# Sharing the block transfers between two queues, with three buffers of turned media, in a perceiver kernel

### What does this kernel compute?

```python
def _L0_xattn_ref(x, latents, key_padding_mask, kv_gate, gamma_media, beta_media, gamma_lat, beta_lat, Wq, Wk, Wv, Wout):
    x = layernorm(x, gamma_media, beta_media)
    latents = layernorm(latents, gamma_lat, beta_lat)
    kv = jnp.concatenate((x, latents * kv_gate), axis=1)
    q = (latents @ Wq).reshape(b, n, HEADS, DIM_HEAD)
    k = (kv @ Wk).reshape(b, f + n, HEADS, DIM_HEAD)
    v = (kv @ Wv).reshape(b, f + n, HEADS, DIM_HEAD)
    sim = jnp.einsum('bqhd,bkhd->bhqk', q * SCALE, k)
    ...
    attn = jax.nn.softmax(sim, axis=-1)
    out = jnp.einsum('bhqk,bkhd->bqhd', attn, v).reshape(b, n, HEADS * DIM_HEAD)
    return out @ Wout
...
x = x + _L0_xattn_ref(ctx_1024, _layernorm(x, axis=-1), mask_BxS2_bk0, ...)
x = x + _L0_attn_ref(_layernorm(x, axis=-1))      # self-attention over the 64 latents of a batch
x = x + _L0_ffn_ref(_layernorm(x, axis=-1), ...)  # shared expert + top 2 of 8 experts
```

### What was edited?

Each set of 16 block transfers is cut in two: SyncE sends the blocks of the lower two row groups, GpSimd those of the upper two, with a semaphore for each half, for media and probabilities alike. The six-slot ring becomes three buffers of three tiles; two lie in `probs`, the third in `pack`, which holds the probability pairs at other times. On VectorE the statistics of the next batch's media come later in the scores and earlier behind them, `u_lo` and `q_lo` change places with media tiles, and ScalarE's order follows. In the setup the latents' two normalisations are folded into one, with gamma and beta applied by columns on ScalarE after the transpose, and the product of queries comes between the halves of the latent keys. The diff, cut:

```diff
-    TURN = ONE_DMA * NB * NB
+    TURN = ONE_DMA * NB * NB // 2
...
-        xturn = probs[:].rearrange("p a b -> p (a b)")[:, 0:RING * D].rearrange("p (s c t j) -> p s c t j", s=RING, c=NB, t=DT)
+        xturn = [probs[:].rearrange("p a b -> p (a b)")[:, i * 3 * D:(i + 1) * 3 * D] for i in range(2)] + [pack[:, 0:3 * D]]
...
+        def turned(g):
+            n = len(GROUPS[g])
+            return xturn[g % 3][:, 0:n * D].rearrange("p (c s t j) -> p c s t j", c=NB, s=n, t=DT)
...
-        def send_media(queue, b, g):
+        LOWER, UPPER = range(0, NB // 2), range(NB // 2, NB)
...
+        def send_media(queue, ready, b, g, groups):
             k, n = GROUPS[g][0], len(GROUPS[g])
             queue.wait_ge(s_tx, MT * b + k + n)
-            s = turn_slot(k)
-            for a in range(NB):
+            for a in groups:
                 m = n if GROUPS[g][-1] < FULL or a < REMB else n - 1
                 for c in range(NB):
                     queue.dma_start(xT[Q * c:Q * c + Q, a, k:k + m, :, :].rearrange("p k t j -> p k (t j)"),
-                                 xturn[Q * a:Q * a + Q, s:s + m, c, :, :].rearrange("p s t j -> p s (t j)")).then_inc(s_xt[g], ONE_DMA)
+                                    turned(g)[Q * a:Q * a + Q, c, 0:m, :, :].rearrange("p s t j -> p s (t j)")).then_inc(ready[g], ONE_DMA)
+
+        def send_probs(queue, ready, b, t, groups):
+            queue.wait_ge(s_tp, NT * b + t + 1)
+            if b > 0:
+                queue.wait_ge(s_v, 2 * (b - 1) + t // 2 + 1)
+            elif t == 0:
+                queue.wait_ge(s_lp, 2 * NT)
+            elif t == 2:
+                queue.wait_ge(s_wvl, 1)
+            for a in groups:
+                for c in range(NB):
+                    queue.dma_start(pT[t // 2][Q * c:Q * c + Q, t % 2, a, :, :], pturn[Q * a:Q * a + Q, c, :, :]).then_inc(ready[t], ONE_DMA)
 
         @block.sync
         def _(sp):
@@ -221,29 +238,17 @@
                 else:
                     sp.dma_start(slots[0:REM32, row_slot(0, FULL), :], ctx_rows[FULL * P:FULL * P + REM32, :]).then_inc(s_x0[g], 16)
 
-            def send_probs(b, t):
-                sp.wait_ge(s_tp, NT * b + t + 1)
-                if b > 0:
-                    sp.wait_ge(s_v, 2 * (b - 1) + t // 2 + 1)
-                elif t == 0:
-                    sp.wait_ge(s_kp, NT)
-                elif t == 2:
-                    sp.wait_ge(s_wvl, 1)
-                for a in range(NB):
-                    for c in range(NB):
-                        sp.dma_start(pT[t // 2][Q * c:Q * c + Q, t % 2, a, :, :], pturn[Q * a:Q * a + Q, c, :, :]).then_inc(s_pt[t], ONE_DMA)
...
-            for g in range(0, len(GROUPS), 2):
-                send_media(sp, 0, g)
+            for g in range(len(GROUPS)):
+                send_media(sp, s_xt, 0, g, LOWER)
...
                 for t in range(NT):
-                    send_probs(b, t)
+                    send_probs(sp, s_pt, b, t, LOWER)
                 if b < B - 1:
                     sp.wait_ge(s_sim, NC * NT * (b + 1))
-                    for g in range(0, len(GROUPS), 2):
-                        send_media(sp, b + 1, g)
+                    for g in range(len(GROUPS)):
+                        send_media(sp, s_xt, b + 1, g, LOWER)
...
             pool.memset(mask_u8[:], 1).then_inc(s_zero, 1)
-            pool.wait_ge(s_id, 5)
-            pool.wait_ge(s_cst, 2)
-
-            def latent_rstd(n):
-                pool.wait_ge(s_lst, 3 * (n + 1))
-                pool.tensor_tensor(lrstd[:], lmv[:, :, 1], half[:, 0:TT], ALU.pow).then_inc(s_lrs, 1)
+            pool.memset(pack[:], 0.0).then_inc(s_zero, 1)
+            pool.wait_ge(s_id, 7)
 
             def media_rstd(b, part):
                 ks = slice(PARTS[part][0], PARTS[part][-1] + 1)
@@ -299,23 +301,31 @@
                                                   head_of[:, i:i + 1], None, ALU.mult)
                 last.then_inc(s_qn, 1)
 
-            latent_rstd(0)
-            latent_rstd(1)
+            pool.wait_ge(s_lst, 3)
+            pool.tensor_tensor(lrstd[:], lmv[:, :, 1], half[:, 0:TT], ALU.pow).then_inc(s_lrs, 1)
             media_rstd(0, 0)
-            pool.memset(pack[:], 0.0).then_inc(s_zero, 1)
             media_rstd(0, 1)
-            send_media(pool, 0, 1)
-            pool.wait_ge(s_qtl, NT)
+            for g in range(2):
+                send_media(pool, s_xu, 0, g, UPPER)
+            pool.wait_ge(s_lpl, NT)
             queries(0)
-            send_media(pool, 0, 3)
-            for b in range(B - 1):
-                pool.wait_ge(s_sf, NC * NT * b + NC)
-                queries(b + 1)
-                media_rstd(b + 1, 0)
-                media_rstd(b + 1, 1)
-                pool.wait_ge(s_sim, NC * NT * (b + 1))
-                send_media(pool, b + 1, 1)
-                send_media(pool, b + 1, 3)
+            for g in range(2, len(GROUPS)):
+                send_media(pool, s_xu, 0, g, UPPER)
+            for b in range(B):
...
+            for b in range(B):
+                send_probs(pool, s_pu, b, 0, UPPER)
+                if b < B - 1:
+                    pool.wait_ge(s_sf, NC * NT * b + NC)
+                    queries(b + 1)
+                send_probs(pool, s_pu, b, 1, UPPER)
+                send_probs(pool, s_pu, b, 2, UPPER)
+                if b < B - 1:
+                    media_rstd(b + 1, 0)
+                    media_rstd(b + 1, 1)
+                send_probs(pool, s_pu, b, 3, UPPER)
+                if b < B - 1:
+                    pool.wait_ge(s_sim, NC * NT * (b + 1))
+                    for g in range(len(GROUPS)):
+                        send_media(pool, s_xu, b + 1, g, UPPER)
 
         @block.scalar
...
                     act.wait_ge(s_tp, n)
                 else:
                     act.wait_ge(s_zero, 2)
+                if t == 0:
+                    act.wait_ge(s_xt[2], TURN * (b + 1))
+                    act.wait_ge(s_xu[2], TURN * (b + 1))
                 copy(pack16[:, 0:KP, 1], probs[:, t % 2, 0:KP], rinv[:, t:t + 1])
                 for i in range(2):
...
+            act.wait_ge(s_col, 2)
+            for dt in range(DT):
+                act.wait_ge(s_ltp, dt + 1)
+                act.activation(latT[:, dt, :], [*pu, *pv][dt][:], ACT.Identity, bias=bl_col[:, dt:dt + 1], scale=gl_col[:, dt:dt + 1]).then_inc(s_lth, 1)
+                act.activation(latT2[:, dt, :], [*pu, *pv][dt][:], ACT.Identity, bias=blg_col[:, dt:dt + 1], scale=glg_col[:, dt:dt + 1]).then_inc(s_lth, 1)
...
-            copy(wk[0][:], wkc, WEIGHT_SCALE).then_inc(s_wkh, 1)
-            for k in range(2):
+            copy(wk[0][:], wkc, WEIGHT_SCALE).then_inc(s_wkc, 1)
+            for k in range(0, 4):
                 media_hi(0, k)
-            for dt in range(DT):
-                act.wait_ge(s_lt2, dt + 1)
-                copy(latT[:, dt, :], [*pu, *pv][dt][:]).then_inc(s_lth, 1)
-            for k in range(2, 6):
+            for t in range(NT):
+                act.wait_ge(s_lp, t + 1)
+                copy(qT[0][:, t, :], psim[t][:]).then_inc(s_lph, 1)
+            act.dma_start(wv_f, wv.rearrange("(t p) n -> p t n", p=P)).then_inc(s_wv, 16)
+            for k in range(4, 6):
                 media_hi(0, k)
             mask_bias(0)
-            for t in range(NT):
-                act.wait_ge(s_q0, t + 1)
-                copy(qT[0][:, t, :], psim[t][:]).then_inc(s_qth, 1)
-            act.dma_start(wv_f, wv.rearrange("(t p) n -> p t n", p=P)).then_inc(s_wv, 16)
-            for k in range(6, 10):
-                media_hi(0, k)
-            act.wait_ge(s_wkg, NT)
-            for t in range(NT):
-                act.wait_ge(s_kp, t + 1)
-                copy(klT[0][:, t, :], [*pu, *pv][t][:]).then_inc(s_kh, 1)
-            for k in range(10, MT):
-                media_hi(0, k)
             act.wait_ge(s_wkl, 1)
             for dt in range(DT):
                 q_hi(0, dt)
+            for k in range(6, 8):
+                media_hi(0, k)
+            for t in range(NT):
+                act.wait_ge(s_lp, NT + t + 1)
+                copy(klT[0][:, t, :], [*pu, *pv][t][:]).then_inc(s_lph, 1)
+            for k in range(8, MT):
+                media_hi(0, k)
             act.wait_ge(s_gsq, 1)
             for t in range(DT):
                 last = act.activation(gm_sq[:, t, :], ident[:], ACT.Identity, bias=gm_mean[:, t:t + 1], scale=0.0)
...
-                    mask_bias(b + 1)
-                    media_hi(b + 1, 3)
-                    q_hi(b + 1, 2)
-                    q_hi(b + 1, 3)
-                    media_hi(b + 1, 4)
+                    for k in range(0, 3):
+                        media_hi(b + 1, k)
+                    for dt in range(DT):
+                        q_hi(b + 1, dt)
+                    for k in range(3, 5):
+                        media_hi(b + 1, k)
                 u_hi(b, 0, 0)
                 if not last:
-                    for k in range(5, 9):
+                    for k in range(5, 7):
```

(150 more changed lines are left out.)

48 lines of the change are left out of this document (13 added, 35 removed).

### What does the profiler show before the change?

The page is one execution under the profiler, slowest core; times in us unless marked ns, Lnnn a source line. Parts: engine busy times, 40 slices in busy tenths (PEclk is TensorE's granted clock), DMA queues, the critical chain, the costliest instruction groups (busy, mean ns, idle before and its releaser), DMA issues. The chain is left out here.

```text
span 1451.9 us, 24017 instructions
## 1 busy us (share of the span) xinstructions
PE 1131.2 (78%) x9332; PEld 785.7 (54%) x9333; DVE 801.2 (55%) x1681; ACT 547.1 (38%) x725; POOL 258.2 (18%) x421
## 2 busy tenths in 40 slices
PE   2869688669658768658678778777899779987997
PEld 1435564555545555446466466465544557665765
DVE  7644734654654563662663663523677766626662
ACT  3412322433332331332342342322435656626561
POOL 3610131051051041023032032000002111111010
PEclk8989889879879879888889889888899989999999
DMA  5331242234233334234235233222146666416630
GB/s 206 113 112 36 72 121 88 67 91 130 63 94 121 74 86 132 64 76 154 51 81 162 52 80 94 52 80 116 32 173 261 234 234 233 173 61 235 231 118 31
DMA packets 95799, 169.91 MB, mean 117 GB/s; under 512 B 20478, under 2 KB 65534, under 8 KB 86462
## 3 DMA queue, kind: packets, MB, share of 16 engines
q1 hardware_dynamic: 73936, 128.93, 27.7%
q10 hardware_dynamic: 13214, 25.88, 5.3%
q0 software_dynamic: 8528, 13.39, 3.4%
HBM read 110.97 MB, written 1.05 MB: 77 GB/s over the span
## 5 line engine op out<-in xcount | busy, mean ns | idle before, releaser
L739 PE MATMUL p_u<-probs_t,media_slots 128*128 128x256 f16 (+1 forms) x832 | 243.9, 293 | 131.1 <-issue 76.1
L740 PE MATMUL p_u<-probs_t,media_slots 128*128 128x256 f16 (+1 forms) x832 | 243.3, 292 | 0.0
L741 PE MATMUL p_u<-probs_t,media_slots 128*128 128x256 f16 (+1 forms) x832 | 242.8, 292 | 0.0
L739 PE MATMUL p_sim<-media_cols,q_keyspace 128*128 128x384 f16 (+3 forms) x640 | 192.2, 310 | 60.8 <-DMA media_cols<-probs 26.6
L740 PE MATMUL p_sim<-media_cols,q_keyspace 128*128 128x384 f16 (+3 forms) x640 | 192.1, 310 | 0.0
L1204 DVE SCALAR_TENSOR_TENSOR weights_split<-w_f,weights_split 128x512 f16<-128x512 f32 x288 | 178.5, 686 | 22.4 <-ACT weights_split L1101 21.7
L741 PE MATMUL p_sim<-media_cols,q_keyspace 128*128 128x384 f16 (+3 forms) x640 | 189.0, 308 | 0.0
L739 PEld LDWEIGHTS p_u<-probs_t,media_slots 128*128 128x128 f16 (+1 forms) x832 | 86.6, 104 | 153.2 <-issue 134.9
L550 DVE CUSTOM_DVE_ANT_0 probs<-p_sim,mask_bias 128x384 f32<-128x384 f32 (+2 forms) x128 | 73.3, 573 | 149.4 <-PE p_sim L741 149.4
L355 ACT ACTIVATE probs<-probs,minus_row_max 128x1696 f32<-128x1696 f32 x32 | 54.7, 1709 | 268.1 <-DVE minus_row_max L559 268.1
L323 ACT ACTIVATE media_slots<-media_slots,rstd 128x512 f16<-128x512 f32 (+1 forms) x104 | 88.6, 865 | 176.2 <-DVE media_slots L499 174.2
(11 more groups left out here) (261 smaller groups left out, 2198.4 us busy)
## 6 DMA issues: line engine op xcount, KB each, us to landing
w_f<-w SPq DMA_DIRECT2D x72, 1024.0 KB, 5.5
probs_t<-residual SPq DMA_DIRECT2D x512, 56.0 KB, 2.0
media_slots<-ctx ACTq DMA_DIRECT2D x5, 3072.0 KB, 12.6
media_cols<-probs POOLq DMA_DIRECT2D x256, 48.0 KB, 1.9
media_cols<-probs SPq DMA_DIRECT2D x224, 48.0 KB, 2.0
media_slots<-ctx SPq DMA_DIRECT2D x3, 1024.0 KB, 15.0
media_slots<-ctx ACTq DMA_DIRECT2D x1, 2560.0 KB, 12.9
residual<-x SPq DMA_DIRECT2D x2, 1024.0 KB, 5.6
```

The lines of the kernel that those rows point to most:

```text
L739: pe.matmul(out_, lhs[0], rhs[0], start=first, stop=False)
L740: pe.matmul(out_, lhs[0], rhs[1], start=False, stop=False)
L741: return pe.matmul(out_, lhs[1], rhs[0], start=False, stop=last)
```

### What were the times without the change?

| what | value |
| --- | --- |
| time, median of 3 runs | 1450.51 us (1443.76 to 1452.62) |
| time of the profiled execution | 1453.84 us |
| its span in the trace | 1451.9 us |
| TensorE, VectorE, ScalarE, GpSimd busy | 1131.2, 801.2, 547.1, 258.2 us |
| first scores of batch 0 begin, last of batch 7 | 83.7 us, 931.7 us |
| length of one batch in the middle | 114 us |
| TensorE busy, and its granted clock, in 428 to 542 us | 84.8 us, 0.85 of full speed |
| the same in the second half, 1000 to 1452 us | 398.5 us, 0.95 |
| issue to landing of a block transfer of probabilities, median | 2.0 us |

### Did it help?

Change in run time: -14.3%.

| | before | after |
| --- | --- | --- |
| median of 4 runs each | 1450.50 us | 1241.93 us (1237.82 to 1245.14) |
| ratio, 95% interval | | 0.8567 (0.8534 to 0.8600) |
| span of the profiled execution | 1451.9 us | 1241.7 us |
| first row maximum of batch 0 | 95.7 us | 98.0 us |
| mean length of a batch, batch 1 to batch 7 | 112.8 us | 85.4 us |

The last four rows are read from the starts of VectorE's row maxima in both traces; a batch counts from its first row maximum to that of the next, its mean over batches 1 to 6. The spans differ by 210.2 us: 188.7 in the seven batch boundaries (24.4 in the first, 27.4 on average in the other six), 6.2 in the scores of the last batch, 17.6 behind them, and minus 2.3 in the setup.

The account below looks back on a forecast made before the run. TensorE's order was taken to bound the batches, standing still about 30 of 114 us each. Gains of 168 us at seven boundaries, about 10 in the last batch and 2 in setup gave 180, 1271; new waits made it 1275 (1230 to 1325).

Parts of the forecast that it names:

- The wait ahead of the first product with the media: TensorE's 8.8 us wait for the second row tile's transfers: halved sets save some 4 us, and some 3 by earlier scores' end.
- The third buffer: In the batches, three buffers end VectorE's 7.4 and 8.1 us stalls, and TensorE's 7.0 and most of its 5.9 us.
- The wait for the low half behind five media tiles: TensorE's 8.1 us wait in each batch for a low half that VectorE delivers late: 3 us expected to stay.
- The sum of a batch: Gain at each of seven batch boundaries: 3 + 4 + 5 + 7 + 5 = 24 us, 168 us in all.
- The last batch and what follows: About 10 us gained in the last batch, which has no next media; the second half stays.
- The setup: Before the batches: first scores may begin some 7 us sooner, but queries stand behind two sets on GpSimd; 2 us gained.
- The way to the other side: Queues slow each other or GpSimd's issues hold TensorE 25 us more per batch, setup 10 us longer: 1470 us; slower 0.03.

### Why was the prediction right?

**The outcome and its main cause.** The forecast was 1275 us (1230 to 1325) and a gain of 180 us by sum; measured were 1242 us and a gain of 209 us. The main cause is that each set of 16 block transfers is issued by two queues at once. With the halved sets alone in the batches (ring and order as before, setup new) the kernel took 1277 us against 1445; with all the rest of the change but whole sets it took 1388 us in one run. SyncE took 10.0 us to issue a whole set of probabilities and takes 5.0 for half a set, and VectorE's waits for transfers (96.6 us for a free slot of the ring, 75.8 us before it turns probabilities) and most of TensorE's behind them fall away. The forecast named the right waits, and their sum was close. Its shares were not right: of 24 us for each boundary between two batches it gave 7 to the halved sets and 12 to the three buffers, but the halved sets alone took 22.3 us off a batch. As all parts went in together, the total hides this: the halves did far more than forecast, and buffers and order less (the forecast left them the other 17 us; with them and whole sets a batch took 105.0 us against 112.8, 7.8 less).

**The wait ahead of the first product with the media.** The forecast took 4 us off this wait and 3 us more by an earlier end of the scores, 7 us in all. From a batch's first row maximum to this product it was 36.8 us and is 28.0, 8.8 us less (mean of six batches). The wait itself fell from 8.8 to 3.1 us in the batches shown, and row maxima one to four are 32.3 us apart instead of 39.4; these two overlap, since the product starts ahead of the fourth row maximum. VectorE no longer waits 3.6 us on average, 21 times, before it turns the next row tile's probabilities. This step held and was a little too small. The forecast took the time of a set, 8.7 us, from GpSimd; the sets that count here were SyncE's, at 10.0 us.

**The third buffer.** The forecast gave the end of VectorE's stalls at the ring (7.4 and 8.1 us per batch), and with them TensorE's 7.0 us and most of its 5.9 us, to the three buffers. That step was wrong in its cause. With the ring of six slots and the order of before and the halved sets kept, VectorE's stalls at the ring were 16.1 us over all batches, against 96.6 before; TensorE's wait ahead of the product with Wv fell from 6.2 to 1.9 us on average and its waits for media columns left the list. With three buffers and whole sets, VectorE still waited 69 us for a free buffer. So the halves did most of this as well, by emptying each slot sooner. Buffers and order are worth about 36 us together beside the halves: with three buffers and the old order the kernel took 1264 us, with the ring and the new order 1278, with both as before 1277. So the three buffers alone give some 13 us, the new order nothing without them and 22 us more with them.

**The wait for the low half behind five media tiles.** The forecast left 3 us of 8.1; 3.9 us stayed on average. With the order of before put back and the rest kept it was 6.4 us.

**The sum of a batch.** The forecast was 24 us for each boundary; it was 27.4 in six of them and 24.4 in the first, 188.7 us in all instead of 168. The six by stretches of TensorE's work, in us:

| stretch (mean of six batches) | before | halved sets alone | after | gain forecast | gain |
| --- | --- | --- | --- | --- | --- |
| first row maximum to first product with the media | 36.8 | 27.9 | 28.0 | 7 | 8.8 |
| from there to the second product with the media | 29.8 | 27.5 | 24.4 | 5 | 5.4 |
| from there to the next first row maximum | 46.2 | 35.1 | 33.1 | 12 | 13.1 |

What the sum left out is, by estimate, the clock. TensorE's waits fell by 21.5 us a batch, less than the 24 forecast. An estimate from the granted clock (length of the working stretches times the share of the clock that was missing) gives 8.4 us lost in a batch before and 2.6 after, and this difference of 5.9 us makes up the 27.4. Single stretches before ran at 0.65, 0.50 and 0.57 of full speed for 6.4, 4.3 and 4.0 us. The Trainium skill, in TensorE: Matmul & The Clock Gate (HAM oscillation — how this bites in real kernels), tells that a wait for a DMA lowers the clock and that the work behind it then starts slowly. The trace agrees, with 0.50 to 0.65 behind each wait, two of which were for low halves and not for a DMA. That the clock is the rest is argued from these rows, not isolated. It does not mean that the clock was worth that before: with throwaway matmuls in the four waits of the kernel before, the clock in the batches rose from 0.86 to 0.96, and the mean batch stayed at 112.8 us. What TensorE gained it spent waiting for the next transfer or low half. In this kernel a slow clock behind a wait is paid for only when the wait that follows is gone as well.

**The last batch and what follows.** The forecast was 10 us; the time from the last batch's first row maximum to the end fell by 23.8: 6.2 us in its scores, 8.1 from its fourth row maximum to its last product with Wv (51.1 and 43.0 us), and 9.5 in the second half (457.3 and 447.8 us). So the last batch itself gave 14.3. TensorE's waits from its scores on, before and then after, show two differences: 5.6 us in the second half (`p_bank`), which the change doesn't touch, and 11 us ahead of the last batch's products (`p_u`), in part before the fourth row maximum:

```profile
PE p_bank L1516 <- issue: 31.3, 7, 9.8
PE p_u L739 <- issue: 16.8, 2, 8.8
```

```profile
PE p_bank L1520 <- issue: 25.7, 7, 10.5
PE p_u L740 <- DMA probs_t<-residual: 5.8, 2, 3.9
```

The 9.5 us can't be put down to the change: with throwaway matmuls in the waits of the kernel before, the same second half took 445.4 us.

**The setup.** The forecast was 2 us gained. The first scores begin 11 us sooner (72.6 against 83.7 us), but the first row maximum comes at 98.0 instead of 95.7 us. Whether that is a loss is not clear, as the unchanged setup brought it at 90.0 us in the kernel with throwaway matmuls. As the forecast said, the queries stand behind other work on GpSimd, and the late media groups come after them. TensorE's waits up to 800 us name both:

```profile
PE p_sim L740 <- POOL q_now_lo L300: 15.8, 1, 15.8
PE p_sim L740 <- DMA media_cols<-probs: 13.7, 3, 12.3
```

**The way to the other side.** The forecast's strongest objection was that the two queues slow each other, or that GpSimd's longer chain of work holds TensorE up in each batch. Neither came: a transfer of probabilities lands 2.4 us (SyncE) and 2.1 us (GpSimd) after its issue, against 2.0 before, and behind the setup TensorE's list of waits names GpSimd no more. The Trainium skill says in DMA: Bandwidth & Descriptors (Issuing engines are not separate DMA queues) that transfers issued by several engines run on the same 16 DMA engines; no run here shows on which they ran. It also says there that issuing from several engines saves only the time to initiate the transfers, usually small beside the transfer itself. Here it was not small: the time to issue 16 of them (8.7 us on GpSimd, 10.0 on SyncE) was over four times that from issue to landing (2.0 us), and saving half of it was the main effect.

### What carries over to other kernels?

Where a step needs many small transfers, count their issue time on the queue as its latency, and take it from the queue that issues them: 16 of them took 8.7 us on GpSimd and 10.0 on SyncE here, and a second idle queue halves that without a byte less being moved. When a producer waits for a free buffer, ask first what empties it: faster emptying of the six slots did more here than the larger buffers. When several parts of a change aim at the same waits, test each alone: a sum that comes out does not say which part removed them. Sum a boundary by its last releaser in each stretch, and count a slow clock behind a wait only if the wait after it goes too.

### What did the runs show of the hardware?

Filling TensorE's waits with work that nobody reads kept its clock up (0.86 to 0.96 of full speed over the batches) and on average bought no time in the batches (112.8 us each, as before). With both queues at work GpSimd needed 0.50 us for an issue, SyncE 0.59 us, no more than SyncE alone before (0.59 us for the probabilities); GpSimd's issues of media blocks even fell from 0.545 to 0.496 us, also where its sets stayed whole but lay in the three buffers, while 0.545 came back with the ring. So that figure goes with the layout of the blocks, not with the number of queues.
